# A convolution and gating stage on one core: epsilon moved to ScalarE, the gate in fp32, VectorE's step reordered and given four slots to add

**Profile.** One profiled execution on the slowest core, in us unless ns is written; L12 is line 12 of the kernel. 1 busy time (PEld: TensorE's weight loads), 2 busy tenths in 40 slices (PEclk: granted clock), 3 DMA queues, 4 the chain that ended last, 5 costly groups with the idle time before them and its releaser, 6 DMA issues.

```text
span 684.9 us, 16371 instructions
## 1 busy us (share of the span) xinstructions
PE 642.9 (94%) x4646; PEld 594.5 (87%) x4646; DVE 476.9 (70%) x1489; ACT 397.7 (58%) x1231; POOL 422.7 (62%) x463
## 2 busy tenths in 40 slices
PE   3799999999999799999999999999999999999994
PEld 2788888888888688888888899999999999999993
DVE  3689889889988467778777675566666666566551
ACT  1667777777777344454444555666566666666551
POOL 6634553563563106777777674788777777777724
PEclk9799999999999899999999999999999999999998
DMA  3194223223222214555556449988888888888697
GB/s 119 57 319 120 72 79 105 72 79 105 71 72 84 71 58 150 170 170 166 169 171 184 141 106 209 190 145 146 138 135 139 135 136 137 137 138 137 109 205 103
DMA packets 76867, 89.88 MB, mean 131 GB/s; under 512 B 10888, under 2 KB 70920, under 8 KB 76296
## 3 DMA queue, kind: packets, MB, share of 16 engines
q0 software_dynamic: 25728, 34.42, 29.4%
q1 hardware_dynamic: 51080, 54.71, 28.1%
HBM read 45.62 MB, written 47.65 MB: 136 GB/s over the span
## 4 chain that ended last, share of the span: by engine, by line
PE 71%; DMA 10%; ACT 6%; DVE 5%; issue 4%; POOL 3%; SPq 0%; POOLq 0%; DVEq 0%; ACTq 0%
PE bank L1587 10%; PE bank L1487 6%; PE bank L1406 5%; PE bank L1407 5%; PE bank L1408 5%; PE bank L1578 5%; PE bank L1463 4%; DMA routed_sum<-scratch 4%; PE bank L1653 3%; PE bank L1623 3%; DMA out_x<-routed_sum 3%; PE bank L1501 3%; PE bank L1433 2%; PE bank L1470 2%; PE bank L1458 2%
## 5 line engine op out<-in xcount | busy, mean ns | idle before, releaser
L770 POOL DMA_INDIRECT routed_sum<-scratch x75 | 116.7, 1555 | 35.7 <-ACT scratch L959 14.0
L722 POOL DMA_INDIRECT routed_rows<-scratch,slots x96 | 95.5, 995 | 28.8 <-issue 28.8
L1240 DVE SCALAR_TENSOR_TENSOR scratch<-scratch,bank 128x176 f32<-128x176 f32 x112 | 44.6, 398 | 85.5 <-ACT scratch L935 85.5
L935 ACT ACTIVATE scratch<-bank 128x176 f32<-128x176 f32 x144 | 45.9, 319 | 91.6 <-PE bank L1408 90.4
L1406 PE MATMUL bank<-wu_hi,xT_hi 128*128 (+1 forms) x288 | 93.8, 326 | 0.0
L1407 PE MATMUL bank<-wu_lo,xT_hi 128*128 (+1 forms) x288 | 93.1, 323 | 0.0
L1408 PE MATMUL bank<-wu_hi,xT_lo 128*128 (+1 forms) x288 | 92.8, 322 | 0.0
L844 ACT ACTIVATE scratch<-bank,nmax 128x128 f32<-128x128 f32 x256 | 72.0, 390 | 18.1 <-DVE nmax L1085 17.8
L1587 PE MATMUL bank<-ident,scratch 128*128 128x128 f32 x576 | 73.4, 283 | 2.3 <-DVE scratch L1177 2.3
L1587 PEld LDWEIGHTS bank<-ident,scratch 128*128 128x128 f32 x576 | 68.4, 195 | 3.1 <-issue 2.5
L1487 PEld LDWEIGHTS bank<-scratch 128*128 128x128 f32 x512 | 65.1, 196 | 2.0 <-issue 1.2
(11 more groups left out here) (197 smaller groups left out, 1751.6 us busy)
## 6 DMA issues: line engine op xcount, KB each, us to landing
scratch<-routed_rows SPq DMA_DIRECT2D x112, 136.5 KB, 2.6
scratch<-in_w_up SPq DMA_DIRECT2D x16, 396.0 KB, 3.3
scratch<-in_w_dn SPq DMA_DIRECT2D x16, 288.0 KB, 3.8
routed_sum<-pad_row SPq DMA_DIRECT2D x2, 2176.0 KB, 12.4
scratch<-in_x SPq DMA_DIRECT2D x32, 128.0 KB, 2.1
out_x<-routed_sum POOLq DMA_DIRECT2D x8, 512.0 KB, 9.6
scratch<-in_ctx_t SPq DMA_DIRECT2D x16, 192.0 KB
routed_rows<-pad_row SPq DMA_DIRECT2D x17, 136.5 KB, 3.0
```

The source lines that it names most:

```text
L722: g.indirect_dma_start(xs, bass.IndirectOffsetOnAxis(ap=slots[:, t.r * 8 + k:t.r * 8 + k + 1], axis=0), rows[t.r], None).then_inc(x_scatte ...
L770: g.indirect_dma_start(targets[b % ARRAYS], bass.IndirectOffsetOnAxis(ap=ids, axis=0), y_out[u.x % Y_BUFS], None, compute_op=ALU.add).then ...
```

**Starting point.**

- Median of 3 runs: 685.67 us (684.88 to 686.16)
- Time of the profiled execution: 686.62 us
- Span of its profile: 684.9 us, mean granted clock 0.98
- Busy over the span: PE 94%, PEld 87%, DVE 70%, ACT 58%, POOL 62%
- From 270 to 340 us, inside the middle stage: PE 69.46, DVE 54.92, ACT 33.36, POOL 52.77 us of 70

**Computes.**

```python
x = x + attention(layernorm(x))
# convolution over l, per head h of 8 features
kv  = einsum('bhil,bhjl->bijhl', ctx, ctx)           # symmetric in i, j
out = causal_conv(kv, ssm_kernel) + kv * D
x = x + einsum('bijhl,bhil->bjhl', out, layernorm(x))
# experts: gate, top 6 of 16, weighted sum, and one shared expert
xn = layernorm(x)
w, ids = top_k(softmax(xn @ gate_w.T), 6)
w = w / (w.sum(-1) + 1e-20)
x = x + sum_over_experts(w * swiglu(xn, w13, w2)) + swiglu(xn, sw13, sw2)
```

**Change tried.** GpSimd no longer adds epsilon to the variances; ScalarE does, into a new tile. The gate's two operands stay fp32, with two matmuls in place of six on split halves, so the split of the gate's weights and VectorE's `rest_x3` go. VectorE adds slots 4 to 7 of the first half onto slots 0 to 3, and `add_slots` of that half takes five matmuls. In VectorE's list `gate_maximum` and `gate_weights` come ahead of `make_x3`, the kv products of the next head after it, and `shift_rows` after `place_rows`, the second half of the kv products and `name_rows`. The first tile's second half of sums and its `make_x3` are done in its own step.

```diff
             def rows_rstds(k, q, x):
 
                 first, last = 0 if q else 1, 2 if x else 1
-                if q:
-                    pool.wait_ge(q_stats, q.n + 1)
-                if x:
-                    pool.wait_ge(x3_stats, x.n + 1)
-                g.tensor_tensor(ve[:, first:last], rows_mv[:, first:last, 1], eps[:, first:last], ALU.add).then_inc(rows_eps, 1)
                 pool.wait_ge(rows_eps, k + 1)
...
+            def add_eps(k, q, x):
+
+                first, last = 0 if q else 1, 2 if x else 1
+                if q:
+                    act.wait_ge(q_stats, q.n + 1)
+                if x:
+                    act.wait_ge(x3_stats, x.n + 1)
+                wait(act, rows_rstd, k)
+                a.activation(rows_ve[:, first:last], rows_mv[:, first:last, 1], ACT.Identity,
+                             bias=eps[:, 0:1]).then_inc(rows_eps, 1)
...
                     q_statistics(nx)
                 if x:
                     x3_statistics(x)
+                if nx or x:
+                    add_eps(cur.n + 1, nx, x)
                 if nx:
                     norm_q(nx)
...
+            def add_half(t):
+
+                dve.wait_ge(conv_taken, t.n * 4 + 2)
+                v.tensor_tensor(z[0][:, 0:4 * GP], z[0][:, 0:4 * GP], z[0][:, 4 * GP:8 * GP], ALU.add).then_inc(half_added, 1)
...
             def step(cur, x, sh, nx):
+                mix(cur, 0)
                 if sh:
-                    rest_x3(sh)
-                mix(cur, 0)
+                    gate_maximum(sh)
                 mix(cur, 1)
                 if sh:
-                    gate_maximum(sh)
+                    gate_weights(sh)
+                add_half(cur)
                 if cur.n == HS - 1:
                     rest_x(units[0])
+                if x and x.n > 0:
+                    make_x3(x)
                 if nx and nx.n > 1:
                     toep_diag(nx)
                     make_kv(nx, 0)
-                if x:
-                    make_x3(x)
-                if sh:
-                    gate_weights(sh)
                 mix(cur, 2)
-                if nx or x:
-                    shift_rows(cur.n + 1, nx, x)
                 if sh:
                     place_rows(sh)
                 if nx and nx.n > 1:
                     make_kv(nx, 1)
                 if x:
                     name_rows(x)
+                if nx or x:
+                    shift_rows(cur.n + 1, nx, x)
                 mix(cur, 3)
+                if cur.n == 0:
+                    make_x3(cur)
...
             def add_slots(t, lc):
-                pe.wait_ge(conv_taken, t.n * 4 + 2 * lc + 2)
+                if lc == 0:
+                    pe.wait_ge(half_added, t.n + 1)
+                else:
+                    pe.wait_ge(conv_taken, t.n * 4 + 4)
 
                 wait(pe, x3_made, t.n)
-                for s in range(SLOTS):
+                slots_left = [s for s in range(SLOTS) if lc == 1 or s < 4 or s == 8]
+                for s in slots_left:
                     ins = mm(sums[:, lc * P:(lc + 1) * P], z[lc][:, s * GP:(s + 1) * GP], ident[:, :],
-                             start=(s == 0), stop=(s == SLOTS - 1), skip_group_check=True)
+                             start=(s == slots_left[0]), stop=(s == slots_left[-1]), skip_group_check=True)
                 ins.then_inc(sums_done, 1)
...
             def gate(t):
-                pe.wait_ge(x3T_lo_ready, t.n + 1)
+                pe.wait_ge(x3T_ready, t.n + 1)
                 for c in range(DC):
-                    ins = three(gates, (x3T_hi[:, c, :], x3T_lo[:, c, :]),
-                                (gw_hi[:, c * E:(c + 1) * E], gw_lo[:, c * E:(c + 1) * E]), c == 0, c == DC - 1)
+                    ins = mm(gates, x3T[:, c, :], gw[:, c * E:(c + 1) * E], start=(c == 0), stop=(c == DC - 1),
+                             skip_group_check=True)
                 ins.then_inc(gate_done, 1)
...
                 if sh:
                     gate(sh)
-                if x:
+                if x and x.n > 0:
                     add_slots(x, 1)
...
                 add_slots(cur, 0)
+                if cur.n == 0:
+                    add_slots(cur, 1)
                 if nx:
                     turn_q(nx)
```

More of the change, by code:

```diff
@@ L128, in build @@
         wd_rest = sb("wd_rest", [P, NW_HALF], F32R)
-        gw_hi = sb("gw_hi", [P, DC * E], F32R)
-        gw_lo = sb("gw_lo", [P, DC * E], F32R)
+        gw = sb("gw", [P, DC * E])
         ident = sb("ident", [P, P])
@@ L145, in build @@
                                       for name in ("queries_hi", "queries_lo")]
-        x3T_hi = sb("x3T_hi", [P, DC, P], F32R)
-        x3T_lo = sb("x3T_lo", [P, DC, P], F32R)
+        x3T = sb("x3T", [P, DC, P])
+        spare_rows = sb("spare_rows", [P, D])
         hT_hi = sb("hT_hi", [P, 4 * P], F32R)
@@ L166, in build @@
         x3_st = sb("x3_st", [P, 6])
+        rows_ve = sb("rows_ve", [P, 2])
         rows_mv = sb("rows_mv", [P, 2, 2])
@@ L217, in build @@
         attT = carve("a", D)
-        gw = attT[:, 0:DC * E]
         w_latup = carve("a", 4 * D)
@@ L271, in build @@
         consts_made = sem("consts_made")
-        gw_split = sem("gw_split")
         x_loaded = sem("x_loaded")
@@ L328, in build @@
         conv_taken = sem("conv_taken")
+        half_added = sem("half_added")
         mixed_zeroed = sem("mixed_zeroed")
@@ L336, in build @@
         x3_turned = sem("x3_turned")
-        x3T_hi_ready = sem("x3T_hi_ready")
-        x3T_lo_ready = sem("x3T_lo_ready")
+        x3T_ready = sem("x3T_ready")
         gate_done = sem("gate_done")
@@ L456, in _ @@
             sp.dma_start(w_out, w_o).then_inc(consts_loaded, 16)
-            sp.dma_start(gw, gate_w).then_inc(consts_loaded, 16)
+            sp.dma_start(gw[:, :], gate_w).then_inc(consts_loaded, 16)
             load_stage(0)
@@ L665, in _ @@
             pool.wait_ge(consts_loaded, 16 * 4)
-            g.tensor_copy(gw_hi[:, :], gw).then_inc(gw_split, 1)
-            pool.wait_ge(gw_split, 1)
-            g.tensor_tensor(gw_lo[:, :], gw, gw_hi[:, :].bitcast(F32), ALU.subtract).then_inc(gw_split, 1)
             split_up(0)
@@ L711, in rows_rstds @@
                 wait(pool, x3_normed, k - 2)
-                g.tensor_tensor(rstd[:, first:last], ve[:, first:last], half_neg[:, first:last],
+                g.tensor_tensor(rstd[:, first:last], rows_ve[:, first:last], half_neg[:, first:last],
                                 ALU.pow).then_inc(rows_rstd, 1)
@@ L853, in batch @@
             def batch(b, n1, n2):
-                if isinstance(b, int) and b == 0:
-                    act.wait_ge(gw_split, 2)
-                else:
+                if not isinstance(b, int) or b > 0:
                     take_attT(b - 1)
@@ L923, in norm_x3, with take_x3T @@
                              scale=rstd[:, 1:2]).then_inc(x3_normed, 1)
-            def round_x3(t):
+            def take_x3T(t):
                 act.wait_ge(x3_turned, t.n + 1)
-                a.copy(x3T_hi[:, :, :], misc_b[:, 0:D].rearrange("p (c n) -> p c n", c=DC)).then_inc(x3T_hi_ready, 1)
+                a.copy(x3T[:, :, :], misc_b[:, 0:D].rearrange("p (c n) -> p c n", c=DC)).then_inc(x3T_ready, 1)
             def gate_exponent(t):
@@ L979, in step @@
                 if x:
-                    round_x3(x)
+                    take_x3T(x)
             take_attT(B - 1)
             q_statistics(tile(0))
+            add_eps(0, tile(0), None)
             norm_q(tile(0))
@@ L995, in unit_step @@
                 if s == 1:
-                    round_x3(tile(HS - 1))
+                    take_x3T(tile(HS - 1))
                 if h and s != 3:
@@ L1189, in finish_x3 @@
                 dve.wait_ge(x3_vec, 1)
-                v.bn_aggr(rows_mv[:, 1, :], x3_st[:, :]).then_inc(x3_stats, 1)
+                v.bn_aggr(rows_mv[:, 1, :], x3_st[:, :]).then_inc(x3_vec, 1)
+                dve.wait_ge(x3_vec, 2)
+                dve.wait_ge(rows_rstd, HS + 1)
+                v.tensor_scalar(rows_ve[:, 1:2], rows_mv[:, 1, 1:2], EPS, None, ALU.add).then_inc(rows_eps, 1)
             def norm_x3(t):
@@ L1203, in name_rows @@
                 v.tensor_copy(rows[t.r][:, D + E:ROW].bitcast(I32), token_ids[:, t.n:t.n + 1]).then_inc(ids_made, 1)
[L1205 to L1208, removed]
             def gate_maximum(t):
@@ L1356, in _ @@
             last = tile(HS - 1)
-            rest_x3(tile(HS - 2))
             make_x3(last)
@@ L1378, in unit_step @@
                     hidden(cur, None if b is None else expert[b])
-                if s == 1:
-                    rest_x3(last)
                 if s == 4:
@@ L1700, in step @@
                     turn_x3(x)
-            pe.wait_ge(gw_split, 2)
             pe.wait_ge(tables_made, 6)
```

**Effect.** The kernel now needs 0.95% more time.

| | before | changed | ratio, 95% interval |
|---|---|---|---|
| first measurement | 685.91 us (4 runs) | 692.0 us (4 runs, 689.5 to 694.5) | 1.0095 [1.0063, 1.0127] |
| measured again beside the experiments | 684.8 us (10 runs) | 691.13 us (7 runs) | 1.0108 [1.0074, 1.0141] |

An eleventh run of the kernel before in the second row took 800.8 us at a mean granted clock of 0.75 and is left out.

The account below looks back on a forecast made before the run. TensorE was taken to bound the middle stage at 9.13 us a step, then a VectorE and ScalarE loop at 9.31. With +2.3 us over 13 steps and 1.2 gained in the last, about +1 us gave 686.8 us, range 678 to 693.

Parts of the forecast that it names:

- TensorE's saving: Middle stage, each step: four fewer matmuls save 0.93 us, the gate falls from 0.70 to about 0.37; little arrives.
- The forecast of 19 us over the stage: Middle stage: fall in TensorE's own work, with a step's work down to about 7.7 us.
- The loop's length: Middle stage, loop through VectorE and ScalarE: 9.31 us a step, 0.18 longer than before, +2.3 us over 13 steps.
- the add of 512 columns: VectorE's new add in each step: about 0.60 us, judged by the 0.73 us that 640 columns occupy it.
- The rival: Middle stage: shorter loop, GpSimd's scatters and root set the pace near 8.3 us a step, 674 us; no chance of its own.
- The sum: Whole kernel: +2.3 us from 13 steps, first two about cancelling, last gaining 1.2, so about +1 us.
- The last steps: End of the middle stage: the last step, without kv products, gains 1.2 us.
- The first two steps: Start of the middle stage: about cancel, the first getting longer and the second shorter by 1.3 us.

**Why the kernel got slower, and where the prediction was right or wrong.**

**The main cause** is VectorE's list. Each step is a loop: gate, x3, its statistics, the reciprocal root, the shift, the norms, the turns, the next gate. The change lengthened VectorE's part of it, with x3 behind the gate's weights and a new add of 0.69 us, and the shift behind ranks, kv products and names; a step then took 9.3 us in place of 9.13. With everything changed but VectorE's list in its old order the kernel took 682.44 us, against 691.13 as it was made and 684.8 before. With VectorE's add left out and TensorE summing all nine slots it took 683.74 us. The longer plain step accounts for 2.3 of the about 6 us; the rest lies in single steps and outside them, as told below.

**TensorE's saving was real and found no path.** I forecast that four matmuls fewer and an fp32 gate take more than 1 us of TensorE's work out of a step and that little of it arrives. TensorE's busy time fell by 13.5 us over the span, and it then sat idle 1.11 us a step, waiting for the normed query. My figure of 7.7 us for TensorE's work in a step was a wrong sum: 9.13 less 0.93 for the matmuls and 0.33 for the gate is 7.87. The forecast of 19 us over the stage was not reached in busy time. A part is that TensorE's second turn now starts 0.49 us after the first, 0.05 us behind the end of ScalarE's second norm, in place of 0.22.

**The loop's length was right.** I forecast 9.31 us from the gate's maximum to the next, against 9.13 before, by adding durations of the kernel before in the new order: 6.26 us through VectorE's list to the shift's end, and 3.05 us back to the gate. Ten of the first twelve intervals measured 9.29 to 9.36 us, and VectorE's part 6.21. The one operation that no row had, the add of 512 columns, I took as 0.60 us of VectorE's time; it lasted 0.69 us and held the next operation back 0.61. The Trainium skill, in "VectorE: DVE Perf Modes", section "The TRN2 errata", gives 691 ns for an fp32 add of that size; the trace agrees.

**The rival did not come about in the changed kernel.** GpSimd's scatters were to pace the stage with a step of 8.3 us, at 674 us. The terms I gave for it, six scatters at 1.26 us and 0.90 for the root, add up to 8.46, which by the same reckoning is 677 us. The loop took 9.3 us, and GpSimd waited over 1 us a step for the variances. With VectorE's old order the rival's mechanism did appear: GpSimd then waited for no other engine from 262 to 350 us, a scatter held the root back, and the step was 8.66 us.

**The sum was too small: about +1 us forecast, +6.1 and +6.3 measured.** The time stayed within the range, but near its upper end. Terms were missing or mis-sized:

- *The last steps.* I wrote that the last head's step, without kv products, gains 1.2 us. It lost 0.6 (9.98 before, 10.60 after), and the last three intervals took 28.65 us, against 27.05 before: +1.6. I had shortened VectorE's list, but there the root binds: the shift waited 1.01 us for it and came 6.06 us after the gate's maximum as ever. And the step ahead of it waits for a tile of normed rows stored and loaded again. From the end of ScalarE's norm to the turn on TensorE it is 2.9 us before and after. But from the shift to the next gate's maximum this made 5.28 us out of 4.58 before, and 4.99 out of 3.24 after: 0.7 us lost then, 1.75 now. That interval grew from 9.85 to 11.05 us. The turn on TensorE, before and after, and the shift of the last head's step:

```profile
373.52 0.44 PE L1653 MATMUL bank<-ident,scratch 128*128 128x128 f32 x2 [0.92 <-DMA scratch<-x3n_scratch]
```

```profile
378.81 0.44 PE L1659 MATMUL bank<-ident,scratch 128*128 128x128 f32 x2 [1.32 <-DMA scratch<-x3n_scratch]
...
385.70 0.16 DVE L1149 SCALAR_TENSOR_TENSOR shift<-rows_mv,rstd 128x1 f32<-128x1 f32 x1 [1.01 <-POOL rstd L702]
```

- *The eighth interval.* In both profiled executions of the changed kernel GpSimd's root took 1.19 or 1.20 us there in place of 0.71, and ScalarE started its epsilon operation 0.28 us late, after 0.36 us of idle time that no other engine explains. The interval grew to 9.93 us in one of them. With epsilon on GpSimd, and in the kernel before, no root of the stage took over 0.72 us and the eighth interval was like its neighbours. What causes either delay stays open.
- *The clock.* In the other execution TensorE waited 1.75 us in that interval and then had a granted clock of 0.51, its 1.2 GHz level, for 3.5 us, and the step took 11.36 us. In the first it kept a granted clock of 1.00 through a wait of the same 1.75 us. With four idle transposes that cut TensorE's gap from 1.11 to 0.73 us the median was 691.82 us, no better. Over 37 runs of the kernel before and 11 of the changed one the mean granted clock averaged 0.9859 and 0.9837. Within each kernel a run with 0.001 less took 0.4 to 0.5 us longer (a straight line through its runs). So about 1 us of the difference in time goes with the clock. The runs show that the two go together, not which drives which.
- *The first two steps.* I let them cancel. From the root of the second head's query to the first gate's maximum it took 14.50 us before and 14.80 and 15.99 in the two executions after, the longer with the clock at 0.50 from 240 to 245 us.

The spans of the two profiled executions, 688.3 and 692.7 us, are 3.4 and 7.8 us over the 684.9 of the kernel before. Of this, 0.3 and 1.5 us lie in the first two steps, 3.0 and 4.3 in the first twelve intervals, 1.6 and 1.6 in the last three. The part behind the last gate's maximum took 0.6 and 2.3 us more. The part ahead of the second head's root took 2.1 and 1.9 us less; there the kernel before had a granted clock of 0.87 over its first 40 us and the changed one 0.96. With one profiled execution of the kernel before, it isn't settled whether the parts outside the stage differ by the change or by chance.

**Epsilon.** ScalarE's operation takes 0.30 us for two columns, but the way from the statistics to the root grew only from 0.42 to 0.46 us in a plain step. The Trainium skill, in "ScalarE: Activation LUTs", section "Rules for kernel authors", names about 0.3 us for each activation; the trace agrees. The root was ready 0.18 us ahead of the shift, and with epsilon back on GpSimd the plain step stayed at 9.31 us and the kernel took 690.68 us, which can't be told from 691.13. Only the long eighth interval went with it.

**What to carry to other kernels.**

When an engine is full and a loop through others is nearly as long, taking work from the full engine wins only the slack of the loop; write the loop down operation by operation, in the new order, before moving work onto one of its members. In an in-order list, place first what another engine waits for (here x3 and the shift), and let work that nobody waits for (kv products, weights, ranks) fill the waits. Ask as well which engine comes next: with VectorE's order put right, GpSimd was full and the step stopped at 8.66 us. In steps at the ends of a stage, ask again which branch of the loop binds, since the one that was shortened there may not be it.

**What was not expected of the hardware.**

- TensorE's clock fell to half after a wait of 1.75 us in one execution and did not after a wait of the same length in another; waits of 1.11 to 1.26 us in every step left it at 1.00 between 262 and 320 us.
- The same GpSimd power operation on 128x2 values took 0.71 us in most steps and 1.19 or 1.20 us in one step of the changed kernel, in the eighth interval of both profiled executions, and 1.20 us in the same interval with the idle transposes added. In the kernel before and with epsilon on GpSimd none of the stage took over 0.72 us.
- In all six profiled executions with epsilon on ScalarE, that operation started 0.28 us late in the eighth interval, after an idle time of 0.36 us for which the profile names no other engine.
